# Moving part of an attention's output projection into its last two units, and half-size products at its start

## The diff under test

Products 4, 5 and 6 of the eight query and key products leave `project` and run as halves between the opening's maxima, and the late products and values are halved as well. In the last head group, groups 0 to 2 of the output are transposed ("hidden"), multiplied by Wo ("projected"), added and measured in units 2 and 3; their variance is made in unit 3, and their square root behind the last exponential. The bias is added to H on GpSimd in unit 1 rather than at the end. The output stage keeps group 3, with its statistics apart. VectorE scales groups 0 and 3, ScalarE and GpSimd scale 1 and 2 (before: 1 to 3). Cut to its core:

```diff
-        def norm_stats(dve, link):
-
+        def norm_var(dve, link, lo=0, hi=NT):
+
+            c = slice(lo, hi)
             normed_by_dve[0] += 1
-            dve.tensor_tensor(ln_a[:], stats[:, :, 1], stats[:, :, 4], ALU.subtract)
-            dve.tensor_tensor(ln_b[:], stats[:, :, 2], stats[:, :, 5], ALU.add)
-            link(dve.tensor_tensor(mean[:], stats[:, :, 1], stats[:, :, 4], ALU.add))
-            dve.scalar_tensor_tensor(ln_a[:], ln_a[:], 0.25, ln_a[:], ALU.mult, ALU.mult)
-            dve.tensor_scalar(ln_b[:], ln_b[:], 1.0 / P, LN_EPS, ALU.mult, ALU.add)
-            link(dve.tensor_scalar(mean[:], mean[:], 0.5, None, ALU.mult))
-            link(dve.tensor_tensor(var[:], ln_b[:], ln_a[:], ALU.add))
+            dve.tensor_tensor(ln_a[:, c], stats[:, c, 1], stats[:, c, 4], ALU.subtract)
+            dve.tensor_tensor(ln_b[:, c], stats[:, c, 2], stats[:, c, 5], ALU.add)
+            link(dve.tensor_tensor(mean[:, c], stats[:, c, 1], stats[:, c, 4], ALU.add))
+            dve.scalar_tensor_tensor(ln_a[:, c], ln_a[:, c], 0.25, ln_a[:, c], ALU.mult, ALU.mult)
+            dve.tensor_scalar(ln_b[:, c], ln_b[:, c], 1.0 / P, LN_EPS, ALU.mult, ALU.add)
+            link(dve.tensor_scalar(mean[:, c], mean[:, c], 0.5, None, ALU.mult))
+            link(dve.tensor_tensor(var[:, c], ln_b[:, c], ln_a[:, c], ALU.add))
             dve.sem_inc(var_ready, 1)
+
+        def norm_root(dve, link, lo=0, hi=NT):
+
+            c = slice(lo, hi)
             dve.wait_ge(std_ready, normed_by_dve[0])
...
-            def values_of(pe, g, bank):
-                for k in range(4):
+            def values_of(pe, g, bank, lo=0, hi=4):
+                for k in range(lo, hi):
                     last = pe.matmul(bank[:, k * P:(k + 1) * P], hT_g[:, g % 2, k * P:(k + 1) * P], bw_sb[:, 2, :],
                                      start=True, stop=True)
-                last.then_inc(v_done, 1)
+                if hi == 4:
+                    last.then_inc(v_done, 1)
...
-                        for n, drained in ((4, 3), (5, 4)):
-                            pe.wait_ge(t_copied, drained)
-                            product(pe, n).then_inc(qk_done, 1)
-                        pe.wait_ge(sel_by_act, 3)
-                        product(pe, 6).then_inc(qk_done, 1)
...
-                LATE = [4, 6, 8, 10]
+                LATE = {0: (4, 0), 1: (4, 1), 3: (5, 0), 4: (5, 1), 6: (6, 0), 7: (6, 1), 8: (7, 0), 10: (7, 1),
+                        11: (8, 0), 12: (8, 1), 13: (9, 0), 15: (9, 1)}
+
+                BETWEEN = {(2, 4): [("hidden", 0, 0, 0)], (2, 5): [("projected", 0, 0, 0)],
+                           (2, 6): [("hidden", 1, 0, 0)], (2, 7): [("projected", 1, 0, 0)],
+                           (3, 3): [("hidden", 2, 0, 0)], (3, 4): [("projected", 2, 0, 0), ("variance", 2, 0, 0)]}
+                BY_DVE = "max", "turn", "hidden", "projected"
...
+                            if last:
+                                yield from BETWEEN.get((s, kt), ())
...
-                closing += [("context", UNITS - 1, 0, 0), ("turn", UNITS - 1, 0, 0)]
+                closing += [("root", UNITS - 1, 0, 0), ("context", UNITS - 1, 0, 0), ("turn", UNITS - 1, 0, 0)]
...
+                                if s == 1 and last:
+                                    pool.tensor_tensor(H[:], H[:], brow[:, 1:2, :].broadcast_to([P, NT, P]), ALU.add
+                                                       ).then_inc(base_ready, 1)
...
+                            elif kind == "hidden":
+
+                                dve.wait_ge(dve_filled, place + 1)
+                                dve.tensor_copy(hT_g[:, s % 2, :], bank[:, 0, :]).then_inc(dve_drained, 1)
+                            elif kind == "projected":
+
+                                dve.wait_ge(dve_filled, place + 1)
+                                dve.wait_ge(base_ready, 1)
+                                dve.tensor_tensor(work[:, 4 * s:4 * s + 4, :],
+                                                  bank[:, 0, :].rearrange("p (t c) -> p t c", t=4),
+                                                  H[:, 4 * s:4 * s + 4, :], ALU.add).then_inc(dve_drained, 1)
+                                dve.wait_ge(dve_drained, place + 1)
+                                for t in range(4 * s, 4 * s + 4):
+                                    last = dve.bn_stats(stats[:, t, :], work[:, t, :])
+                                last.then_inc(stats_done, 1)
+                            elif kind == "variance":
+                                dve.wait_ge(stats_done, EARLY)
+                                norm_var(dve, link, 0, 4 * EARLY)
+                            elif kind == "root":
+                                norm_root(dve, link, 0, 4 * EARLY)
+                                dve.scalar_tensor_tensor(shiftn[:, 0:4 * EARLY], mean[:, 0:4 * EARLY], -1.0,
+                                                         rstd[:, 0:4 * EARLY], ALU.mult, ALU.mult)
...
+                            elif kind == "root":
+                                norm_sqrt(act, 0, 4 * EARLY)
...
+                                if a < 8:
+                                    if a == 7:
+                                        pe.wait_ge(head_ready, 4)
+                                    else:
+                                        pe.wait_ge(t_copied, 3 + a % 2 if a < 6 else 4)
+                                    last = product(pe, a, j * QH // 2, (j + 1) * QH // 2)
+                                    if j == 1:
                                         last.then_inc(qk_done, 1)
                                 else:
-                                    pe.wait_ge(head_ready, 3 + a)
-                                    values_of(pe, a, banks[a - 2])
+                                    pe.wait_ge(head_ready, a - 3)
+                                    values_of(pe, a - 6, banks[a - 8], 2 * j, 2 * j + 2)
...
+                            elif kind == "hidden":
+
+                                pe.wait_ge(dve_drained, place)
+                                for t in range(4):
+                                    last = pe.transpose(bank[:, 0, t * P:(t + 1) * P], ctxb[:, 4 * s + t, :], ident)
+                                last.then_inc(dve_filled, 1)
+                            elif kind == "projected":
+
+                                pe.wait_ge(dve_drained, place)
+                                for t in range(4):
+                                    last = pe.matmul(bank[:, 0, t * P:(t + 1) * P],
+                                                     hT_g[:, s % 2, t * P:(t + 1) * P], bw_sb[:, 3, :],
+                                                     start=True, stop=True)
+                                last.then_inc(dve_filled, 1)
...
+                        def statistics(g):
                             dve.wait_ge(x_ready, g + 1)
-
                             for t in range(4 * g, 4 * g + 4):
                                 last = dve.bn_stats(stats[:, t, :], X[:, t, :])
                             last.then_inc(router.stats_done, 1)
+
+                        def by_dve(g, count):
+                            for t in range(4 * g, 4 * g + 4):
+                                dve.scalar_tensor_tensor(H[:, t, :], work[:, t, :], mean[:, t:t + 1], brow[:, 2, :],
+                                                         ALU.subtract, ALU.mult).then_inc(scaled, 1)
+                            for t in range(4):
+                                dve.wait_ge(scaled, count + t + 1)
+                                last = dve.scalar_tensor_tensor(X[:, 4 * g + t, :], H[:, 4 * g + t, :],
+                                                                rstd[:, 4 * g + t:4 * g + t + 1],
+                                                                X[:, 4 * g + t, :], ALU.mult, ALU.add)
+                            last.then_inc(x_ready, 1)
+                            statistics(g)
+
+                        by_dve(0, 0)
+                        dve.wait_ge(p_done, 1)
+                        dve.tensor_tensor(work[:, LAST, :], banks[5].rearrange("p (t c) -> p t c", t=4),
+                                          H[:, LAST, :], ALU.add).then_inc(y_ready, 1)
+                        dve.wait_ge(y_ready, 1)
+                        for t in range(4 * EARLY, NT):
+                            last = dve.bn_stats(stats[:, t, :], work[:, t, :])
+                        last.then_inc(stats_done, 1)
+                        dve.wait_ge(stats_done, NG)
+                        norm_var(dve, link, 4 * EARLY, NT)
+                        for g in range(1, EARLY):
+                            dve.wait_ge(gamma_done, g)
+                            dve.tensor_tensor(X[:, 4 * g:4 * g + 4, :], X[:, 4 * g:4 * g + 4, :],
+                                              H[:, 4 * g:4 * g + 4, :], ALU.add).then_inc(x_ready, 1)
+                            statistics(g)
+                        norm_root(dve, link, 4 * EARLY, NT)
```

(79 more changed lines are left out.)

## The program it belongs to

```python
q = (x @ Wq + bq); k = (x @ Wk + bk); v = (x @ Wv + bv)   # 16 heads of 8
attn = softmax(einsum('bhqd,bhkd->bhqk', q, k) * scale)
context = einsum('bhqk,bhkd->bhqd', attn, v)
y = x + (context @ Wo + bo)                  # x: the normalized input, H below
output = (y - mean(y)) * rsqrt(var(y) + 1e-05) * gamma + beta
# outside: X = X + output, then layer norm of X, router, experts
```

## The kernel as it stood

| what | value |
|---|---|
| launch, median of 3 | 623.69 us |
| the profiled execution, its own time | 627.0 us |
| its span in the trace | 625.2 us |
| TensorE busy | 549.8 us (88%) |
| VectorE busy | 456.6 us (73%) |
| ScalarE busy | 428.0 us (68%) |
| projection's end and opening of the attention | about 157 to 196 us |
| last unit's exponentials | 487.18 to about 504.2 us |
| output stage, to the second router's statistics | 507.65 to 527.51 us |
| adding one group of four tiles on VectorE / its statistics | 0.67 to 0.69 us / 0.87 us |
| granted TensorE clock, 160 to 170 us / 170 to 180 us | 1.00 / 0.55 of full speed |
| granted TensorE clock, 460 to 525 us | 1.00 |

### Profiler output for the unedited kernel

How to read it: one execution, slowest core, us unless ns; L and a number is a source line. 1 busy time by engine, 2 the same in 40 slices (tenths; PEclk the granted TensorE clock), 3 DMA queues, 4 the chain that set the end, 5 groups by cost and what they waited for, 6 DMA issues and landing times. The chain is left out here.

```text
span 625.2 us, 13251 instructions
## 1 busy us (share of the span) xinstructions
PE 549.8 (88%) x4939; PEld 295.0 (47%) x4939; DVE 456.6 (73%) x827; ACT 428.0 (68%) x767; POOL 143.8 (23%) x200
## 2 busy tenths in 40 slices
PE   3994799984877999999999999999999988489994
PEld 2884599982431222222222222222223355289993
DVE  6886444445799999999999999999996037734441
ACT  2326355531644899999999999999999954556560
POOL 1000366741362000000000000000003303067752
PEclk9996599996965999999999999999999999589997
DMA  6925322212444001001010000100000000732212
GB/s 160 374 58 112 70 70 73 70 34 73 151 164 134 21 15 40 14 10 32 15 39 15 17 26 14 39 15 22 19 2 2 2 2 1 136 78 77 71 54 84
DMA packets 33237, 37.63 MB, mean 60 GB/s; under 512 B 4089, under 2 KB 27257, under 8 KB 33113
## 3 DMA queue, kind: packets, MB, share of 16 engines
q1 hardware_dynamic: 29497, 27.74, 15.5%
q0 software_dynamic: 3680, 9.07, 5.4%
HBM read 23.03 MB, written 14.57 MB: 60 GB/s over the span
## 5 line engine op out<-in xcount | busy, mean ns | idle before, releaser
L1378 DVE TENSOR_REDUCE halves<-psum 128x2 f32<-128x1024 f32 x256 | 295.8, 1217 | 11.2 <-PE psum L1459 9.4
L1409 ACT ACTIVATE probs<-psum 128x512 f32<-128x512 f32 x512 | 275.5, 596 | 24.5 <-PE psum L1444 18.6
L1505 PE MATMUL psum<-probs,vst 128*32 128x256 f32 x2048 | 164.5, 394 | 6.7 <-ACT ctxT L1419 6.7
L1459 PE MATMUL psum<-kst,qst 48*128 48x512 bf16 x512 | 106.2, 399 | 8.9 <-DVE halves L1378 8.5
L1444 PE MATMUL psum<-qst,kst 51*128 51x512 bf16 x512 | 108.3, 392 | 0.7 <-DMA qst<-shift_rows 0.7
L810 PE MATMUL psum<-f_xT,f_w_now 128*128 128x128 f32 x736 | 93.0, 281 | 1.5 <-DVE f_xT L711 0.8
L1505 PEld LDWEIGHTS psum<-probs,vst 128*32 128x32 f32 x2048 | 41.1, 108 | 108.1 <-issue 56.9
L810 PEld LDWEIGHTS psum<-f_xT,f_w_now 128*128 128x128 f32 x736 | 88.6, 197 | 2.7 <-DVE f_xT L711 1.4
L1444 PEld LDWEIGHTS psum<-qst,kst 51*128 51x128 bf16 x512 | 27.9, 93 | 103.1 <-ACT probs L1409 92.1
L751 ACT ACTIVATE f_w_now<-w_sb 128x1024 f32 x46 | 48.4, 1056 | 31.8 <-PE psum L810 17.7
L1324 POOL TENSOR_TENSOR shift_parts<-shift,once 128x16 bf16<-128x16 f32 x16 | 3.6, 228 | 272.9 <-DVE shift L1384 272.9
(11 more groups left out here) (202 smaller groups left out, 476.8 us busy)
## 6 DMA issues: line engine op xcount, KB each, us to landing
w_sb<-L_ffn_w SPq DMA_DIRECT2D x1, 4096.0 KB, 15.0
qst<-q_parts SPq DMA_DIRECT2D x60, 48.0 KB
kst<-k_parts SPq DMA_DIRECT2D x28, 96.0 KB
rows<-f_hrow SPq DMA_DIRECT2D x8, 258.0 KB, 4.9
rows<-X SPq DMA_DIRECT2D x8, 256.0 KB, 4.7
k_parts<-parts SPq DMA_DIRECT2D x4, 384.0 KB, 3.0
q_parts<-parts SPq DMA_DIRECT2D x4, 384.0 KB, 3.0
X<-L_attn_a_x SPq DMA_DIRECT2D x2, 512.0 KB, 4.8
```

What stands on the lines that cost most here:

```text
L1378: dve.tensor_reduce(halves[:, s % 2, half, qt, 2 * pair:2 * pair + 2], bank, AX_X, ALU.max, negate=True).then_inc(dve_drained, 1)
L1409: act.activation(probs[:, a % 4, j, :], bank, ACT.Exp, scale=SCALE).then_inc(act_drained, 1)
L1459: last = pe.matmul(bank[:, j, :], qst[at:at + PROWS, s, pair, qt * P:(qt + 1) * P], kst[at:at + PROWS, b, pair, half * 512:(half + 1) * 51 ...
L1505: last = pe.matmul(VALUE_BANK[32 * h:32 * (h + 1), cols], vst[:, b, a, h, :], probs[:, a % 4, h, cols], start=(a + j == 0), stop=(a + j == ...
```

## Timing with the edit

The kernel now needs 0.81% less time.

The changed kernel takes 620.09 us (median of 6 runs, 618.78 to 621.06) where the kernel before took 624.63 us beside it (6 runs, 623.21 to 625.55). The ratio is 0.9919, with a 95% interval of 0.9895 to 0.9942: 5.1 us faster, 3.6 to 6.6. Run again on another occasion it was 0.9919 once more (0.9899 to 0.9938). The time lies inside the forecast range of 614.4 to 620.4 us, near its slow end; the forecast reckoned from 623.7.

A forecast was written before the change was run, and what follows sets the result against it. It took VectorE to bound the output stage and saturated ScalarE, with TensorE just keeping pace, the last two units. Its sum, 5.5 + 2.2 - 1.2 = 6.5 us, led from 623.7 to 617.2 us, between 614.4 and 620.4.

The forecast's parts named there:

- The output stage: Last context to router's statistics, bounded by VectorE: three groups arrive ready, about 14.5 us for 20.2; gain 5.5 us.
- the table load: On ScalarE, the root behind the last exponential needs a table load ahead of the context's copy: about 0.3 us late.
- the entry: Start of the output stage, behind the last context: 0.6 us of the time that stays.
- The last two units: Six TensorE insertions of at most 0.66 us each, mostly hidden from saturated ScalarE by three banks: 1.2 us lost.
- The head: Three full products leave the end of the projection and run as halves between the opening's reductions: gain 2.2 us.
- first term: In the head: the maxima begin about 2 us before 168.12.
- its second: In the opening's reductions: split values no longer hold them up at full clock, some do at low clock; 0.2 us.
- The other side: Head delays the first shift rows, 3 us lost, and insertions stall ScalarE in full: 625.2 us; chance of slower 0.03.
- The first half: In the last two units, on the way to a slower kernel: each insertion stalls ScalarE in full, 4 us.

The follow-up runs named there:

- the fill: Changed kernel with the old head, plus two idle TensorE products behind each of six of the opening's maxima; 0.9931 of the kernel before.

## Afterwards

### Why the forecast held, and which steps missed

**Main cause.** The changed kernel is 5.1 us faster (3.6 to 6.6) by two gains. The first is the head: changed alone, it made the kernel 3.4 us faster (1.2 us either way), since VectorE's first maxima begin 2 us sooner and then run without the stalls that they had at TensorE's lower clock. The second is the output: changed alone, it made the kernel 2.2 us faster (0.9 to 3.5), since VectorE no longer stands before four projections, their statistics and a root at the end of the attention. Its stretch from the last context to the router's statistics went from 20.15 to 13.30 us. That gain is not larger because the same projections, now inside the last two attention units, cost 4.3 us there: with a quarter of the inserted work left that stretch went from 36.92 back to 33.93 us.

**The output stage: right, somewhat small.** The forecast had about 14.5 us for 20.2, and 0.3 for the table load ahead of the context's copy: 5.5 net as it says, 5.4 by its own terms. The trace has 13.30 for 20.15, and 0.25 for the load: 6.6 net. The last group's variance and root take the 2.0 us forecast (513.62 to 514.63 and 517.64 to 518.63), with the wait for the square root hidden behind groups 1 and 2. What was too dear is the entry, 0.33 us for 0.6, and the three waits of 0.26 us for GpSimd's product ahead of an addition, which the forecast had kept and which went. Six traces of kernels with this output stage have 13.3 to 14.0 us, the two with the old one 20.15 and 20.17.

**The router's entry: not foreseen.** ScalarE's last copy used to stand behind the second square root, and the last products and the stage's end waited for it. The change put the copy first: 2.94 us for 3.96. With only that order put back, the entry took 4.02 us again in its trace; about 0.8 us of this is the order, and the rest goes with the granted clock under the last products, which was down to 0.50 of full speed in that trace and 1.00 in the changed kernel's. The timed runs are too wide (0.9922 to 0.9919) to confirm 1 us.

**The last two units: the step that failed.** The forecast had six insertions of at most 0.66 us, most of each hidden by ScalarE's three banks, 1.2 us lost. The measured loss is 4.3. Two things were wrong in it.

The first is the price. It was read from a row of four transpositions, and four true products of the same shape take nearly double. TensorE in the changed kernel:

```profile
495.07 0.66 PE L1543 MATMUL psum<-tab,ctxb 128*128 128x128 f32 x4
495.66 0.39 PE L1486 MATMUL psum<-qst,kst 51*128 51x512 bf16 x2
...
497.62 1.16 PE L1549 MATMUL psum<-bw_sb,b_hT 128*128 128x128 f32 x8
498.71 0.39 PE L1486 MATMUL psum<-qst,kst 51*128 51x512 bf16 x2
```

The four products are 8 instructions in 1.16 us, and the next scores start 1.09 us behind their start, against 0.59 us behind that of the four transpositions. The old output stage had said so: its row of one group's four products holds 8 instructions too.

```profile
508.99 1.16 PE L1602 MATMUL psum<-bw_sb,b_hT 128*128 128x128 f32 x8 [0.25 <-ACT b_hT L1569]
```

The second is the hiding: there is next to none. ScalarE's unbroken row was taken as a sign that tiles lay ready in its banks. A ring of banks hides work only when the engine that fills it is ahead, and in the kernel before it is not:

```profile
494.88 0.48 PE L1444 MATMUL psum<-qst,kst 51*128 51x512 bf16 x2
```

```profile
495.30 0.60 ACT L1409 ACTIVATE probs<-psum 128x512 f32<-128x512 f32 x1
```

The first exponential of a pair starts 0.42 us behind the start of its scores (494.88 to 495.30), in the midst of ScalarE's unbroken row. In the changed kernel it is 0.42 us as well behind a hole, where ScalarE sat idle for it (495.66 to 496.08, 498.71 to 499.13). So the tile comes just in time and none waits in a bank. From pair to pair both engines move by 0.98 us there (scores at 498.80, 499.78 and 500.77; 22 exponentials in 10.90 us). TensorE alone needs 0.90 for two scores and two half sets of value products (492.91 to 493.81, behind a pause), but never gains a lead from that. Whether that is for want of a fourth bank or for the fixed order of scores and values no run separates. So each insertion came out nearly in full: counted from start to start, it set ScalarE back by 0.57 of 0.59 us three times and by 1.07 of 1.09 twice, and by 0.87 once, where ScalarE had a copy of its own to do. That is 4.7 us; an older stall of 0.4 us before the last unit went, and 4.3 is left. With a quarter of the inserted work the holes that had been 0.48 and 0.99 us were 0.16 and 0.32, with all waits and VectorE's work in place, so it is TensorE's time and not a wait for VectorE's banks.

**The head: right in its first term, short in its second.** The maxima were to begin 2 us sooner; they do (14.49 to 14.79 us behind the normalization in the five traces with the new head, 16.74 before). For the reductions the forecast reckoned with the low clock seen there and gave 0.2 us. They gained 1.5 us because the clock didn't stay low. In the kernel before TensorE makes two short products (0.39 us) for each reduction of 1.17 us from 169 to 172 us and is idle for most of that time, and the granted clock, as a share of full speed, is 0.55 from 170 to 180 us. There its full-size values then stall the reductions 0.99 us. With the halves spread between the first reductions it is 1.00 in that stretch. With the old head and idle products in the holes it was 1.00 too and the stall was gone (19.23 us from the first reduction to the shift for 20.75), so it is the clock and not the size of the pieces. The Trainium skill, in "TensorE: Matmul & The Clock Gate", Part 1, says that the clock has two levels, 1.2 and 2.4 GHz, set by how busy the array has recently been; these three stretches agree, at 0.55, 1.00 and 1.00.

**The sum.** Forecast: 5.5 + 2.2 - 1.2 = 6.5 us. By the stages: 6.6 + 1.0 + 3.7 - 4.3 = 7.0. Timed: 5.1 (3.6 to 6.6). That the total came near is luck: three gains that were too small and one loss that was too small cancelled, and the parts stand the other way round. The forecast had 4.3 us from the output and 2.2 from the head; timed alone, they gave 2.2 and 3.4. The 1.9 us between the stages and the times weren't found. The stages do account for the two traces, whose spans are 7.2 us apart, but the traced execution of the kernel before took 627.0 us, where its timed median is 624.63. And stretches that the change doesn't touch differ as much between single executions. In eight traces the normalization starts at 150.1 to 152.8 us, from the shift to the first context it takes 30.6 to 32.7, and from the first instruction behind the router's entry to the end 92.3 to 94.6. So a ledger of one trace each isn't good to better than that.

**The other side.** The way to a slower kernel had every insertion stall ScalarE in full, 4 us, and the head lose 3. The first half came true, at 4.3 us; the second didn't. The first shift rows come 2.08 us behind the shift (2.06 before), so the splits had their slack, and the clock rose rather than fell.

### What to carry to other kernels

Before work is moved beside a saturated engine, look whether the engine that feeds it is ahead: compare the time from filling a buffer to its use in the busy row with the same time behind a pause. Where they are the same (0.42 us in both here), nothing lies ready, and inserted work costs nearly its full length although there are three banks. Price an insertion by a row of the same operation, a float32 product by a product (1.09 us for four here) and not by a transposition of the same shape (0.59). And where an engine with a gated clock works in short bursts, moving real work into its pauses can win more than the work's own time: here 1.5 us in the reductions beside the 2.0 of the work itself.

### What the runs showed of the hardware

- A switch of ScalarE's table between the last exponential and the square root costs 1.30 us from its start to the next activation's start (505.14 to 506.44; 1.29 in five other traces), hardly more than the load's own 1.28 us. The Trainium skill, "ScalarE: Activation LUTs", section "What ACT_TABLE_LOAD costs", has 1283 ns for the load, which agrees, and about 1380 ns of drain on top, 2.66 us in all. The trace shows no such drain there: the last exponential ended at 505.12 and the root began at 506.44, 1.32 us later. The measurement decides, for this place.
- The stretch from the first shift to the first context took between 30.57 us (with the fill) and 32.69 us (changed kernel) in eight traces, and the changed kernel itself has 32.69 us in one trace and 31.62 in another. ScalarE's exponentials come in pairs 1.98 us apart at the lower clock (201.21 to 203.19 in the changed kernel) and 0.98 apart at the upper, and the executions differ in the moment at which the clock rises.
